# The bias and ReLU of an expert's hidden layer as one VectorE maximum, with b1 times W2 added to b2

## The edit

The change computes relu(z + b1) as max(z, -b1) + b1. The maximum goes to the second product; the part b1 @ W2 is worked out once for all experts, on TensorE in two blocks of 32 products, and added to b2. The token number is copied by ScalarE and the residual added by GpSimd.

```diff
--- before.py
+++ after.py
@@ -99,6 +99,7 @@
         w2 = sb("w2", [P, E * FC * D])
         b1_rows = sb("b1_rows", [E * FC, P])
         b1 = sb("b1", [P, E * FC])
+        b1_neg = sb("b1_neg", [P, E * FC])
         b2 = sb("b2", [P, E * D])
         rw = sb("rw", [P, E])
         rb = sb("rb", [P, E])
@@ -205,10 +206,9 @@
         tok = [sb(f"tok{s}", [P, 1], i32) for s in range(SLOTS)]
         h2s = [sb(f"h2s{s}", [P, P]) for s in range(2)]
         w1s = [sb(f"w1s{s}", [P, F]) for s in range(2)]
-        hidb = [sb(f"hidb{s}", [P, F]) for s in range(2)]
         hid = [sb(f"hid{s}", [P, F]) for s in range(2)]
         y1 = sb("y1", [P, D])
-        y2 = sb("y2", [P, D])
+        y2 = [sb(f"y2_{s}", [P, D]) for s in range(2)]
 
         banks = ctx.enter_context(nc.psum_tensor("banks", [P, 8, 512], f32))
         p_on = banks[:, 0, :]
@@ -231,7 +231,7 @@
             tr1 onT_d ema_d2 sim_d mx_d mx0_d fam_d nov_d gate_d x1_d bn2 mv2_d var2_d pw2 nb2 xn2_d hm2_d h2_d
             tr2 h2T_d rt_d lg_d lmax_d lz_d lexp_d lsum_d top_d cand_d cmin_d hot_d rank_d hotn_d hots_d pl_d pl2_d posf_d pos_d
             gg_d cnt0_d cnt0_ok tab0_own table0_d cnt_d pad_at_d tab_own table_d
-            t_h2T t_h2s t_w1s t_hid t_hidb t_hidr t_y t_y1 t_y2 t_fin put_turn""".split()
+            t_h2T t_h2s t_w1s t_hid b2_ps b2_ok t_hidr t_tok t_y t_y1 t_y2 t_fin put_turn""".split()
         S = {n: sem(n) for n in names}
         ld_xa = [sem(f"ld_xa{i}") for i in range(2)]
         ld_xr = [sem(f"ld_xr{i}") for i in range(2)]
@@ -516,6 +516,10 @@
                 if not lives(i, j, 2):
                     return
                 n, slot, rnd = tile_at(i, j, 2)
+                pool.wait_ge(S["t_y2"], n + 1)
+                wait_for(pool, stored[slot], rnd * 16)
+                pool.tensor_tensor(ob[slot][:, :], y2[slot % 2][:, :], tb[slot][:, X1:X1 + D], ALU.add).then_inc(S["t_fin"], 1)
+                pool.wait_ge(S["t_tok"], n + 1)
                 pool.wait_ge(S["t_fin"], n + 1)
                 pool.sem_inc(S["put_turn"], 1)
                 pool.indirect_dma_start(out_rows, bass.IndirectOffsetOnAxis(ap=tok[slot][:, :], axis=0),
@@ -632,16 +636,13 @@
 
             def tile_step(i, j, expert):
                 if lives(i, j, 0):
-                    n, slot, _ = tile_at(i, j, 0)
+                    n, slot, rnd = tile_at(i, j, 0)
                     wait_for(act, S["t_hid"], n - 1)
                     act.activation(w1s[slot % 2][:, :], w1[:, bass.ds(expert(0) * F, F)], ACT.Copy).then_inc(S["t_w1s"], 1)
                     act.wait_ge(S["t_h2T"], n + 1)
                     act.activation(h2s[slot % 2][:, :], p_h2T[slot % 2], ACT.Copy).then_inc(S["t_h2s"], 1)
-                if lives(i, j, 1):
-                    n, slot, _ = tile_at(i, j, 1)
-                    act.wait_ge(S["t_hidb"], n + 1)
-                    wait_for(act, S["t_y"], n - 1)
-                    act.activation(hid[slot % 2][:, :], hidb[slot % 2][:, :], ACT.Relu).then_inc(S["t_hidr"], 1)
+                    wait_for(act, stored[slot], rnd * 16)
+                    act.activation(tok[slot][:, :], tb[slot][:, TOK:TOK + 1].bitcast(i32), ACT.Copy).then_inc(S["t_tok"], 1)
 
             normed1(0)
             mods_out(0, 0)
@@ -679,6 +680,7 @@
                 if m == 0:
                     act.wait_ge(S["b1_T"], 1)
                     act.activation(b1[:, :], p_b1, ACT.Copy).then_inc(S["b1_ok"], 1)
+                    act.activation(b1_neg[:, :], p_b1, ACT.Copy, scale=-1.0).then_inc(S["b1_ok"], 1)
                 run_at(m + 1, unit)
                 run_at(m + 1, onT_out)
                 run_at(m + 2, square)
@@ -907,21 +909,19 @@
                 if lives(i, j, 1):
                     n, slot, _ = tile_at(i, j, 1)
                     dve.wait_ge(S["t_hid"], n + 1)
-                    wait_for(dve, S["t_hidr"], n - 1)
-                    bias = b1[:, bass.ds(expert(1) * FC, FC)].unsqueeze(2).to_broadcast([P, FC, P])
-                    dve.tensor_tensor(hidb[slot % 2][:, :].rearrange("p (c n) -> p c n", c=FC),
-                                      p_hid[slot % 2].rearrange("p (c n) -> p c n", c=FC), bias, ALU.add)\
-                       .then_inc(S["t_hidb"], 1)
+                    wait_for(dve, S["t_y"], n - 1)
+                    floor = b1_neg[:, bass.ds(expert(1) * FC, FC)].unsqueeze(2).to_broadcast([P, FC, P])
+                    dve.tensor_tensor(hid[slot % 2][:, :].rearrange("p (c n) -> p c n", c=FC),
+                                      p_hid[slot % 2].rearrange("p (c n) -> p c n", c=FC), floor, ALU.max)\
+                       .then_inc(S["t_hidr"], 1)
                 if lives(i, j, 2):
-                    n, slot, rnd = tile_at(i, j, 2)
+                    n, slot, _ = tile_at(i, j, 2)
                     dve.wait_ge(S["t_y"], n + 1)
+                    wait_for(dve, S["t_y2"], n)
                     dve.tensor_tensor(y1[:, :], p_y[slot % 2], b2[:, bass.ds(expert(2) * D, D)], ALU.add).then_inc(S["t_y1"], 1)
-                    wait_for(dve, stored[slot], rnd * 16)
-                    dve.tensor_copy(tok[slot][:, :], tb[slot][:, TOK:TOK + 1].bitcast(i32))
                     dve.wait_ge(S["t_y1"], n + 1)
-                    dve.tensor_tensor(y2[:, :], y1[:, :], tb[slot][:, GG:GG + D], ALU.mult).then_inc(S["t_y2"], 1)
-                    dve.wait_ge(S["t_y2"], n + 1)
-                    dve.tensor_tensor(ob[slot][:, :], y2[:, :], tb[slot][:, X1:X1 + D], ALU.add).then_inc(S["t_fin"], 1)
+                    wait_for(dve, S["t_fin"], n - 1)
+                    dve.tensor_tensor(y2[slot % 2][:, :], y1[:, :], tb[slot][:, GG:GG + D], ALU.mult).then_inc(S["t_y2"], 1)
             own0 = [0]
 
             def tab0(ins):
@@ -970,6 +970,14 @@
                 tab0(dve.tensor_scalar(rk02[:, :], rk0[:, :], float(P), None, ALU.mult))
                 dve.scalar_tensor_tensor(tile_row[:, 0:EARLY], ek0[:, :], float(REGION), rk02[:, :], ALU.mult, ALU.add)\
                    .then_inc(S["table0_d"], 1)
+
+            def add_hidden_bias(part):
+
+                dve.wait_ge(S["b2_ps"], part + 1)
+                if part == 0:
+                    dve.wait_ge(S["ld_b"], 16)
+                at = b2[:, 512 * part:512 * part + 512]
+                dve.tensor_tensor(at, at, p_h2, ALU.add).then_inc(S["b2_ok"], 1)
 
             for m in range(-1, HALVES):
 
@@ -999,13 +1007,16 @@
                 run_at(m + 1, norm_clamp)
                 run_at(m - 1, scale2)
                 run_at(m, residual)
+                if m in (0, 1):
+                    add_hidden_bias(m)
                 run_at(m + 2, scale1)
                 router_at(m, router_a)
                 run_at(m, stats2)
                 run_at(m + 3, stats1)
                 router_at(m, router_b)
             dve.wait_ge(S["ld_b"], 16)
-            dve.wait_ge(S["b1_ok"], 1)
+            dve.wait_ge(S["b1_ok"], 2)
+            dve.wait_ge(S["b2_ok"], 2)
             early = early_steps(dve, tile_step)
             early(0)
             router_at(HALVES - 1, place)
@@ -1095,6 +1106,19 @@
             pe.wait_ge(S["ema_n"], 2)
             pe.wait_ge(S["ld_small"], 80)
 
+            def hidden_bias(part):
+
+                wait_for(pe, S["b2_ok"], part)
+                if part == 0:
+                    pe.wait_ge(S["ld_w2"], 16)
+                    pe.wait_ge(S["b1_ok"], 1)
+                for e in range(E // 2 * part, E // 2 * part + E // 2):
+                    for c in range(FC):
+                        at = (e * FC + c) * D
+                        ins = pe.matmul(p_h2[:, (e % 4) * D:(e % 4) * D + D], b1[:, e * FC + c:e * FC + c + 1].to_broadcast([P, P]),
+                                        w2[:, at:at + D], start=(c == 0), stop=(c == FC - 1))
+                ins.then_inc(S["b2_ps"], 1)
+
             def keep_warm(n):
 
 
@@ -1111,6 +1135,8 @@
             def turn_h2(u):
                 pe.wait_ge(S["h2_d"], u + 1)
                 wait_for(pe, S["h2T_d"], u)
+                if u == 0:
+                    pe.wait_ge(S["b2_ok"], 2)
                 for t in range(H):
                     ins = pe.transpose(p_h2[:, t * P:(t + 1) * P], rows_ring[u % RING][:, t, H2:H2 + D], ident[:, :])
                 ins.then_inc(S["tr2"], 1)
@@ -1180,7 +1206,7 @@
                     n, slot, _ = tile_at(i, j, 1)
                     pe.wait_ge(S["t_w1s"], n + 1)
                     pe.wait_ge(S["t_h2s"], n + 1)
-                    wait_for(pe, S["t_hidb"], n - 1)
+                    wait_for(pe, S["t_hidr"], n - 1)
                     for c in range(FC):
                         ins = pe.matmul(p_hid[slot % 2][:, c * P:(c + 1) * P], w1s[slot % 2][:, c * P:(c + 1) * P],
                                         h2s[slot % 2][:, :], start=True, stop=True)
@@ -1201,7 +1227,9 @@
                     pe.matmul(p_count, ones_h[:, :], hot_sum[:, :], start=True, stop=True).then_inc(S["cnt0_d"], 1)
                 run_at(m, ema_sims)
                 router_at(m, router)
```

(4 more changed lines are left out.)

## What the kernel has to compute

```python
# one layer, x: 4 x 1024 x 128, f32; 8 experts, hidden width 512
mod = (_silu(c) @ wmod).reshape(4, 6, 1, 128)        # sa, ca, ga, sb, cb, gb
h = _layernorm(x) * (1 + ca) + sa
out = _gelu(h); out_norm = _normalize(out, -1)
sim = max over earlier tokens of out_norm @ out_norm.T, mixed with out_norm @ ema
x = x + ga * out * (1 - alpha + alpha * exp(-tau * sim))
h = _layernorm(x) * (1 + cb) + sb
probs = softmax(h @ router_W + router_b); e = argmax(probs)
y = jax.nn.relu(h @ W1[e] + b1[e]) @ W2[e] + b2[e]   # each token through one expert
x = x + gb * probs[e] * y
```

## Where the time went without the edit

| | before |
|---|---|
| time, median of 3 runs | 254.26 us (253.42 to 256.72) |
| span of the profiled execution | 250.5 us |
| TensorE products busy | 188.2 us (75%) |
| VectorE busy | 177.1 us (71%) |
| ScalarE busy | 137.1 us (55%) |
| GpSimd busy | 137.5 us (55%) |
| mean granted TensorE clock | 0.900 |
| VectorE busy, 40 to 60 us | 17.75 of 20 us |
| TensorE busy, 170 to 200 us | 27.96 of 30 us |

### Its profile

How to read it: one execution, slowest core, us unless ns; L and a number is a source line. 1 busy time by engine, 2 the same in 40 slices (tenths; PEclk the granted TensorE clock), 3 DMA queues, 4 the chain that set the end, 5 groups by cost and what they waited for, 6 DMA issues and landing times.

```text
span 250.5 us, 4660 instructions
## 1 busy us (share of the span) xinstructions
PE 188.2 (75%) x1113; PEld 139.2 (56%) x1114; DVE 177.1 (71%) x610; ACT 137.1 (55%) x386; POOL 137.5 (55%) x155
## 2 busy tenths in 40 slices
PE   1790469869898498989775345989989898989940
PEld 0140244435456254556444334878989898989930
DVE  3640336998899969798999374987878787878750
ACT  2320848576767586857482182266656565656610
POOL 8330433565747489886847757735363535353540
PEclk9999999995999959965999575599999999999995
DMA  5979711111202021221104913694343435353200
GB/s 151 304 242 330 225 43 43 42 43 44 78 7 82 4 97 42 104 66 63 66 32 150 294 54 128 235 306 138 122 132 113 136 99 143 110 153 97 65 2 0
DMA packets 22729, 28.72 MB, mean 115 GB/s; under 512 B 3210, under 2 KB 18352, under 8 KB 22712
## 3 DMA queue, kind: packets, MB, share of 16 engines
q1 hardware_dynamic: 16280, 15.32, 20.6%
q0 software_dynamic: 3296, 8.46, 9.4%
q10 hardware_dynamic: 3136, 4.75, 6.2%
HBM read 17.08 MB, written 11.89 MB: 116 GB/s over the span
## 4 chain that ended last, share of the span: by engine, by line
PE 36%; DVE 18%; ACT 13%; POOL 12%; issue 11%; ACTq 5%; DMA 2%; POOLq 1%; DVEq 0%; SPq 0%
PE banks L1193 13%; PE banks L1185 13%; ACT xn L547 5%; ACTq L657 4%; POOL expert_rows L484 4%; PE banks L1134 4%; ACT junk L583 3%; DVE rows L793 3%; POOL rstd L442 2%; PE banks L1178 2%; POOL h L458 2%; DVE mx L773 2%; POOL rows L462 2%; DMA wmod<-in_L_wmod 2%; ACT mods L564 1%
## 5 line engine op out<-in xcount | busy, mean ns | idle before, releaser
L521 POOL DMA_INDIRECT out_x<-ob,tok x39 | 38.3, 982 | 42.8 <-DVE ob L924 41.0
L1134 PE MATMUL banks<-onT 128*128 128x512 f32 (+3 forms) x96 | 44.8, 602 | 5.8 <-DVE mx L773 3.8
L1185 PE MATMUL banks<-h2s,w1s 128*128 128x128 f32 x312 | 44.2, 288 | 0.0
L1193 PE MATMUL banks<-w,hid 128*128 x312 | 42.5, 280 | 1.9 <-ACT hid L644 1.9
L484 POOL DMA_INDIRECT expert_rows<-rows,pos x32 | 33.7, 1052 | 13.7 <-issue 7.9
L644 ACT ACTIVATE hid<-hidb 128x512 f32<-128x512 f32 x39 | 24.6, 630 | 30.3 <-DVE hidb L912 30.2
L1185 PEld LDWEIGHTS banks<-h2s,w1s 128*128 128x128 f32 x312 | 40.4, 202 | 0.3
L1193 PEld LDWEIGHTS banks<-w,hid 128*128 128x128 f32 x312 | 38.7, 195 | 2.4 <-issue 2.3
L912 DVE TENSOR_TENSOR hidb<-banks,b 128x512 f32<-128x512 f32 x39 | 26.9, 691 | 8.1 <-PE banks L1185 6.4
L1134 PEld LDWEIGHTS banks<-onT 128*128 128x128 f32 x96 | 18.7, 227 | 20.3 <-issue 11.0
L773 DVE TENSOR_REDUCE mx<-banks 128x1 f32<-128x128 f32 (+7 forms) x32 | 24.0, 751 | 6.3 <-PE banks L1136 5.9
(11 more groups left out here) (173 smaller groups left out, 332.5 us busy)
## 6 DMA issues: line engine op xcount, KB each, us to landing
tb<-expert_rows SPq DMA_DIRECT2D x39, 194.0 KB, 2.4
xa<-in_L_attn_x SPq DMA_DIRECT2D x8, 256.0 KB, 2.7
xr<-in_L_attn_x SPq DMA_DIRECT2D x8, 256.0 KB, 2.7
w<-in_L_ffn_W ACTq DMA_DIRECT2D x1, 2048.0 KB, 9.2
expert_rows<-pad_row SPq DMA_DIRECT2D x8, 194.0 KB, 3.9
expert_rows<-pad_row SPq DMA_DIRECT2D x1, 1358.0 KB, 7.1
out_x<-ob,tok POOLq DMA_INDIRECT x39, 2.3
b<-in_L_ffn_b ACTq DMA_DIRECT2D x1, 512.0 KB, 16.1
```

The source lines that it names most:

```text
L521: pool.indirect_dma_start(out_rows, bass.IndirectOffsetOnAxis(ap=tok[slot][:, :], axis=0), ob[slot][:, :], None, bounds_check=last_row, oo ...
L1134: ins = pe.matmul(p_sim[t % 2][:, c:c + w], mine, onT[:, c:c + w], start=True, stop=not last)
L1185: ins = pe.matmul(p_hid[slot % 2][:, c * P:(c + 1) * P], w1s[slot % 2][:, c * P:(c + 1) * P], h2s[slot % 2][:, :], start=True, stop=True)
L1193: ins = pe.matmul(p_y[slot % 2], hid[slot % 2][:, c * P:(c + 1) * P], w2[:, bass.ds(expert(2) * (FC * D) + c * D, D)], start=(c == 0), sto ...
```

## Measured

Run time went up by 6.6%.

| | before | after |
|---|---|---|
| median of 4 runs | 254.74 us (253.42 to 256.72) | 270.26 us (269.14 to 271.84) |
| ratio, 95% interval | | 1.0657 (1.0601 to 1.0712), slower |
| span of the profiled execution | 250.5 us | 270.1 us (271.84 us as timed) |
| VectorE busy | 177.1 us | 165.7 us |
| ScalarE busy | 137.1 us | 125.0 us |

The change makes the kernel about 6.6% slower, some 16.7 us (0.0657 of 254 us). The ratio is worked out from the undisturbed runs alone, so it isn't exactly the quotient of the two medians, which lie 15.5 us apart.

What follows compares the result with a forecast made beforehand. The prediction took TensorE to set the tile loop's pace and VectorE to be busiest in the front. It summed 254.3 + 10 (front) + 2 (GpSimd) - 1.3 (fill and drain) = 265 us, range 259 to 271.

Steps and rivals of the forecast that it cites:

- late front: Before the tile loop: products queued ahead of the next transposes make VectorE's steps about 10 us late, nearly all reaching the end.
- the gain: Tile loop: 39 tiles gain almost nothing; dropping the Relu counts only where the pipeline fills and drains, about 1.3 us.
- GpSimd's term: Tile loop: puts plus the new addition on GpSimd cost 0 to 4 us over the loop, counted as 2.
- GpSimd's cost per tile: Tile loop: put 0.98 us, at least 0.60 before it, plus the addition: about 2.0 us or more beside TensorE's 1.9.
- The blocks of b1 times W2: Front: two blocks of 32 products, 7.1 us each; the first makes VectorE 6.9 us late, both about 10 us.
- strongest opposite case: Slack in later halves swallows the front's 10 us, fill and drain gains stay: 253 us; faster 0.02, within 2% 0.07.

## Review

### Why the prediction was right and wrong

Direction and a part of the mechanism were right: slower, by a late front and by GpSimd's addition. The size was not: 10.7 us were forecast and about 16.7 us measured, and the two costs had each other's weight. The sum was 10 us for the front, 2 us for GpSimd and 1.3 us gained; the runs put 5.4, 16.4 and 5.1 us in their place. That the total came as near as 6 us is partly luck: the front was counted 4.6 us too dear and the gain 3.8 us too small, and both made up for some of the 14.4 us that GpSimd's term fell short.

**The main cause of the measured time is the residual addition on GpSimd.** With the addition put back on VectorE and all the rest of the change kept, the kernel took 254.20 us, a ratio of 1.0013 to the kernel before, against 1.0657 with it: 0.0644, or 16.4 us. With the addition moved alone, in the kernel before, the kernel took 1.0475 times as long (266.93 us), and the tile loop took 90.5 us, as in the changed kernel (90.3), against 78.4 us. GpSimd then waits for nobody and needs 2.35 us per tile.

**The step that failed is GpSimd's cost per tile.** The prediction said that a put (GpSimd's indirect DMA of a tile's rows) takes 0.98 us and at least 0.60 us before it, that the addition takes a third of the 1268 ns of 512 columns, and that this makes about 2.0 us or more, 0 to 4 us over the loop, counted as 2. The addition took 0.47 us, not 0.42, which is a small error. The large one is the time before the put. The 0.60 us was counted from the end of the put before it, but a put follows the end of its own addition: in that very place VectorE's addition ended 0.88 us before the put, and 34 of the 39 puts of the kernel before began 0.87 to 0.90 us behind their addition. The addition itself used to run on VectorE beside the put before, and at the put that was read the first 0.28 us of the 0.88 us did too. With the addition in GpSimd's own queue none of this can, because the addition starts only when the put before is over. The put then began 0.86 us behind the addition, and 0.88 us with the token copy put back on VectorE and no wait for ScalarE. So the cycle is 0.47 + 0.86 + 0.99 + 0.02 = 2.35 us (with rounding), 2.38 us on average with the turns of the loop (90.33 us over 38 steps). That is 0.3 us per tile more than the average pace of 2.06 us (78.38 us over 38 steps) of the kernel before. Over 38 steps it is 11.95 us instead of 2. The estimate was a lower bound, taken as the value, on an engine that stood right at the pace of the loop.

**The blocks of b1 times W2 were over-sized.** The prediction took two blocks of 32 products at 7.1 us each and about 10 us late in all. A block has 16 products (32 rows of the profile): a miscount of the loops in the diff. (The 6.9 us for the first block is also 6.8 by the prediction's own numbers, 50.0 less 43.19.) The second block took 3.82 us at a granted clock of 1.00. The first took 5.44 us: the granted clock was 0.50 in its first stretch (44 to 46 us, so 1.2 of 2.4 GHz) and 0.80 in the next (46 to 49 us), after TensorE had been idle 1.61 us for the copy of b1. In the kernel before, warm-up products stood in this place, and the clock was 1.00 from 38 to 52 us. So the low clock hid a part of the miscount. The second block was nearly free: VectorE stood only 1.02 us for it against 4.53 us for the first, and it made the front 1.1 to 1.4 us later, where about 3 had been forecast. The front came 6.1 us later in the profile; without the blocks and with the warm-up products in their place the kernel was 6.2 us faster by the ratios (1.0657 to 1.0412) and 5.4 us with the addition on VectorE (1.0013 to 0.9799). That nearly all of it would reach the end was right: every half behind the second block is 7.2 to 7.4 us late, 1.24 us of it from the start and not of the change. This speaks against the prediction's strongest opposite case, that slack in the later halves absorbs the front's delay.

**The gain of the maximum was under-sized.** The prediction said that TensorE sets the pace of the loop and that 39 tiles gain almost nothing, 1.3 us in all at the fill and the drain. Without the blocks and with the addition on VectorE the kernel ran at 0.9799 (0.9715 to 0.9884) of the time before, and at 0.9743 (0.9674 to 0.9812) with the token copy on VectorE as well (249.34 and 248.77 us), 5.1 to 6.5 us less, and 4.0 to 4.7 us of this is the loop (74.42 and 73.68 us instead of 78.38). Between turns the pace stayed 1.9 us per tile, as said. What the prediction left out is the turn of the loop, once in six tiles: there TensorE stood 0.80 us, with no data to wait for, and this fell to 0.13 us. The round of six tiles went from 12.53 to 11.84 us. In the kernel before, Relu ended at 196.29 us and the last product of a round began at 196.52 us; with the maximum alone in place of bias and Relu the hidden layer was ready at 194.80 us for a product at 195.70 us. In both the first transpose behind the turn began 2.1 us after the hidden layer was ready (2.06 to 2.09 us in twelve turns of three traces; 1.9 to 2.0 us with the blocks kept and the addition on VectorE, where TensorE hardly stood at all). My reading is that TensorE's instructions for the turn are worked through in this time, while it still has products to do, so a hidden layer that is ready 0.9 us ahead of its product instead of 0.2 hides 0.7 us more of them. That the stall goes with the maximum is shown, and so is the time from hidden layer to transpose; what fills it is argued from the timelines.

The shares hold in either order. The three steps maximum and token copy (-0.020), blocks (+0.021) and addition (+0.064) add up to +0.066 of themselves, since each is the difference between one run and the next. The check is the run without the blocks, with the addition still on GpSimd, at 1.0412: there the addition costs 0.061 (0.9799 to 1.0412) and the blocks 0.025, which agrees within the intervals. The addition costs more here than in the kernel before (0.064 against 0.048), because GpSimd's 2.35 us also swallow what the maximum gains: both slow loops take 90.3 to 90.5 us, and the fast ones 73.8 and 78.4.

### What to carry to other kernels

An engine that idles 0.9 us per tile isn't free for 0.9 us. Here that idle time was, nearly all of it, the 0.88 us from the end of the data to the start of the put. Measure such a time from the end of what the instruction waits for, not from the end of the instruction before it; then count the engine's whole cycle in the new order, and compare it with the loop's average pace, turns included. Before an addition goes to an engine that issues indirect DMAs, ask whether the put then has to wait for it in the same queue. A shorter chain between two engines can pay even where TensorE is the pace, at the turns, where its own instructions were exposed. And work that doesn't hang on the data, such as a constant folded into a bias, is best kept out of a queue in which a step that others wait for stands behind it. That is advice from the delay seen here; no run put the blocks anywhere else.

### What the runs showed of the hardware

- The indirect DMA that writes a tile's rows begins 0.86 to 0.90 us behind the end of the addition that it waits for (about 0.98 us once per round of six), whether VectorE or GpSimd does the addition: so in 34 of 39 puts of the kernel before and of the kernel after. It takes 0.98 us on GpSimd, and 0.99 us behind GpSimd's own addition.
- GpSimd's addition of 128x128 f32 takes 471 ns and VectorE's 292 ns, 1.6 times. The Trainium skill, "GPSIMD Engine Reference", Key points, calls VectorE about twice as fast in elementwise work; the trace shows somewhat less at this size. The slower addition was the smaller part of the cost: 0.47 us of the 2.35 us cycle, against 0.86 us in which GpSimd waits for its own result.
- From the hidden layer to the first transpose behind the turn of the loop, TensorE needed 2.06 to 2.09 us in twelve turns of three traces (1.9 to 2.0 us in a fourth), with a stall of about 0.8 us in it where its last products came 0.2 us behind their data, and of 0.11 to 0.15 us where they came 0.9 us behind.
- TensorE's products looked 93 to 94% busy both where TensorE set the pace and where it waited for loads.
